# ScalarE's rounding of a tile ahead of the exponential two tiles further on, in the memory turns of a language-model tower

**Trace summary.** One profiled execution on the slowest core, in us unless ns is written; L12 is line 12 of the kernel. 1 busy time (PEld: TensorE's weight loads), 2 busy tenths in 40 slices (PEclk: granted clock), 3 DMA queues, 4 the chain that ended last, 5 costly groups with the idle time before them and its releaser, 6 DMA issues. The chain is left out here.

```text
span 798.4 us, 14382 instructions; the slowest of 8 cores (790.9 to 798.4 us)
## 1 busy us (share of the span) xinstructions
PE 764.0 (96%) x4150; PEld 531.3 (67%) x4150; DVE 693.0 (87%) x2015; ACT 658.4 (82%) x1352; POOL 598.8 (75%) x692
## 2 busy tenths in 40 slices
PE   7988889999999999999999999999999999998978
PEld 5937556767676767666767666766666767676554
DVE  6886799999999999989999999999999998665564
ACT  6532689999999999989999999999999999994553
POOL 0542599888888888888888888888898888872700
PEclk9998899999999999999999999999999999999999
DMA  8300000020002000200020002000200000000000
GB/s 217 131 1 1 1 1 0 1 106 1 2 1 106 2 0 2 106 2 0 2 105 2 2 1 105 2 1 2 105 1 1 1 1 1 1 1 1 1 2 13
DMA packets 5079, 20.64 MB, mean 26 GB/s; under 512 B 2577, under 2 KB 3160, under 8 KB 3946
## 3 DMA queue, kind: packets, MB, share of 16 engines
q1 hardware_dynamic: 5002, 19.73, 7.3%
HBM read 19.46 MB, written 0.26 MB: 25 GB/s over the span
## 5 line engine op out<-in xcount | busy, mean ns | idle before, releaser
L972 POOL TENSOR_TENSOR k_wlow<-k_w,k_whigh 128x512 fp32r<-128x512 f32 x384 | 496.0, 1317 | 76.4 <-ACT k_whigh L1261 76.2
L1451 DVE SCALAR_TENSOR_TENSOR k_w<-bank,k_ew 128x512 f32<-128x512 f32 x512 | 345.9, 680 | 27.7 <-PE bank L1058 12.2
L1257 ACT ACTIVATE k_ew<-bank 128x512 f32<-128x512 f32 x512 | 302.9, 604 | 13.8 <-PE bank L1027 12.8
L1261 ACT ACTIVATE k_whigh<-k_w 128x512 fp32r<-128x512 f32 x384 | 244.6, 637 | 36.1 <-DVE k_w L1451 34.2
L1050 PE MATMUL bank<-k_whigh,k_thigh 128*128 128x512 f32 x384 | 215.8, 562 | 2.9 <-ACT k_kvs L1273 2.9
L1027 PE MATMUL bank<-k_pieces,k_sel 128*128 128x512 f16 x512 | 197.0, 386 | 3.9 <-DVE k_w L1451 3.6
L1058 PE MATMUL bank<-k_wlow,k_thigh 128*128 128x512 f32 x384 | 154.8, 403 | 0.0
L1055 PE MATMUL bank<-k_whigh,k_tlow 128*128 128x512 f32 x384 | 154.1, 401 | 0.0
L1053 PE MATMUL bank<-k_w,k_table 128*128 128x512 f32 x256 | 133.4, 603 | 0.0
L1027 PEld LDWEIGHTS bank<-k_pieces,k_sel 128*128 128x128 f16 x512 | 53.7, 105 | 85.3 <-issue 47.8
L1050 PEld LDWEIGHTS bank<-k_whigh,k_thigh 128*128 128x128 f32 x384 | 74.7, 195 | 25.3 <-issue 16.7
(11 more groups left out here) (302 smaller groups left out, 1103.0 us busy)
## 6 DMA issues: line engine op xcount, KB each, us to landing
k_table<-in_table SPq DMA_DIRECT2D x8, 2048.0 KB, 8.4
k_sel<-in_pair_sel SPq DMA_DIRECT2D x1, 512.0 KB
wtab<-in_w_tables SPq DMA_DIRECT2D x1, 288.0 KB, 3.0
bxcx<-in_ssm_bc SPq DMA_DIRECT2D x1, 256.0 KB, 4.1
wk<-in_wq_pk_keys SPq DMA_DIRECT2D x1, 256.0 KB, 6.4
e_w<-in_w SPq DMA_DIRECT2D x1, 256.0 KB
e_pick<-in_expert_pairs SPq DMA_DIRECT2D x1, 256.0 KB
out<-h SPq DMA_DIRECT2D x2, 128.0 KB, 2.0
```

The costliest lines, as they stand in the source:

```text
L972: G.tensor_tensor(wlow[:, r, :], wt[:, r, :], whigh[:, r, :].bitcast(F32), ALU.subtract).then_inc(s["wlow"], 1)
L1257: A.activation(ew[:, g % 4, :], Z[g % 4][:], ACT.Exp).then_inc(s["exp"], 1)
L1261: A.activation(whigh[:, g % RING, :], wt[:, g % RING, :], ACT.Copy).then_inc(s["whigh"], 1)
L1451: V.scalar_tensor_tensor(wt[:, g % RING, :], Z[g % 4][:], -SHIFT, ew[:, g % 4, :], ALU.is_ge, ALU.mult).then_inc(s["weight"], 1)
```

**Old kernel.**

- time, median of 3 runs: 798.98 us (798.74 to 801.06)
- the profiled execution: 800.19 us, span of its slowest core 798.4 us
- TensorE (PE) busy: 764.0 us, 96%
- VectorE (DVE) busy: 693.0 us, 87%
- ScalarE (ACT) busy: 658.4 us, 82%
- GpSimd (POOL) busy: 598.8 us, 75%
- exponentials, L1257: 512, mean 604 ns
- roundings, L1261: 384, mean 637 ns
- weights on VectorE, L1451: 512, mean 680 ns
- remainders on GpSimd, L972: 384, mean 1317 ns

**Computes.**

```python
sim = jnp.einsum('pbnhd,pkhd->pbnhk', q, pk_keys)
scores, idx = jax.lax.top_k(sim, 16)
score = (scores[0][..., :, None] + scores[1][..., None, :]).reshape(b, n, 8, 256)
final_scores, pk_idx = jax.lax.top_k(score, 16)
final_scores = softmax(final_scores)
k = jnp.einsum('bnhk,bnhkd->bnhd', final_scores, keys_table[ind])
v = jnp.einsum('bnhk,bnhkd->bnhd', final_scores, values_table[ind])
sim = where(causal, jnp.einsum('bihd,bjhd->bhij', q, k), neg)
out = jnp.einsum('bhij,bjhd->bhid', softmax(sim), v)
return out.transpose(0, 2, 1, 3).reshape(b, n, 512) @ Wo
```

**Modification.** In each step of a memory turn ScalarE's list ended with the exponential of tile g+2, in step 4 the copy of the sum, and the rounding of tile g. Now the rounding stands ahead of the other two. Both still wait for the same semaphores, and no other engine's list is touched. Steps without a rounding (each fourth one) stay as they are.

```diff
@@ -1333,12 +1333,12 @@
                             high(n + 1)
                         if jp in (25, 27):
                             copy_pieces(n + 1, (jp - 25) // 2)
+                    if split(jp) and jp not in VECTOR_HIGH:
+                        high_weights(g)
                     if g + AHEAD - 1 < N * JT:
                         exps(g + AHEAD - 1)
                     if jp == LAG and m >= 0:
                         copy_kv(m)
-                    if split(jp) and jp not in VECTOR_HIGH:
-                        high_weights(g)
             zr_copy(N - 1)
             copy_kv(N - 1)
             for it in reversed(range(TT)):
```

**Predicted.** The prediction took TensorE to bound the kernel, busy 98.56 of 100 us in the memory turns. Two thirds of the copy's 16 us delay, 10.5 us, added to 799 us gave 809.5 us, range 800 to 819 us.

**Effect.** The kernel now needs 1.9% more time.

The changed kernel takes 815.12 us (median of 4, 814.36 to 815.7) against 799.42 us of the kernel before (median of 4, 798.74 to 801.06). The ratio is 1.0194, with a 95% interval of 1.0178 to 1.021: 15.7 us slower. In some executions the cores of one die run at a lower granted clock and the time is longer; the ratios in this document leave those executions out, the medians do not, so the ratios decide.

The account below looks back on a forecast made before the run.

Parts of the forecast that it names:

- TensorE sets the pace: In the memory turns TensorE is busy 98.56 of 100 us, so only waits taken from or added to it count.
- The dear place is the start of a turn, where the copy stands: Tile 4 of each turn: TensorE's next sum must wait for ScalarE's copy, already 7.4 us in 15 turns.
- The delay of the copy: At tile 4 the copy starts at about 372.7 instead of 371.63, some 1.05 us later; fifteen turns make 16 us.
- Two thirds of the delay reach the end: Later TensorE waits in the turn may shrink, so of 16 us only two thirds, 10.5 us, were counted.
- A small cost of later exponentials: Later exponentials can hold up VectorE's weights, for which pair scores already wait 29.8 us; unsized, kept for the range.
- Nothing from the earlier rounding: Earlier rounding helps GpSimd, but TensorE needs its remainder only four tiles later, so no gain was counted.
- The strongest argument for the other side: Rounding fills ScalarE's idle time, later weight waits absorb the late copy and shrink 3 us: about 796 us; faster, chance 0.08.

**Why the prediction was right in its mechanism, and what it sized too small.**

The forecast was 809.5 us, 10.5 us more than before, with a range of 800 to 819 us. The kernel took 815.12 us, 15.7 us more: the sum lacked the third of the delay that it had counted as given back.

The main cause of the measured outcome: in step 4 of each turn ScalarE copies the finished sum out of its bank, the next turn's first product on TensorE waits for that copy, and the change puts a rounding, which itself waits for VectorE, and an exponential ahead of it. TensorE's wait grew from 2.9 to 18.7 us, by 15.8 us, and the kernel became 15.7 us slower (799.42 to 815.12 us, ratio 1.0194). With the swap in that one step alone the kernel took 813.48 us; with that one step put back and all others swapped it took 800.98 us. With the copy put ahead of both the rounding and the exponential, all swaps kept, TensorE's wait for it was 2.9 us and the kernel took 802.61 us.

- **TensorE sets the pace: right.** Waits of the other engines grew by far more in sum (ScalarE's for weights from 34.2 to 69.1 us). With the old order put back in step 4 alone, 56.4 us of that wait remained, and the kernel was only 0.19% slower (0.04% to 0.33%).
- **The dear place is the start of a turn, where the copy stands: right.** TensorE's wait for the copy comes 15 times in the trace after, with 18.7 us in all. The 7.4 us that the prediction gave as TensorE's wait before were those of its weight loads; its matmuls waited 2.9 us. The sum went by the delay and did not use them.
- **The delay of the copy, 1.05 us a turn and 16 us in 15 turns: right.** It was added up from VectorE's end of tile 4's weights, a rounding slot and an exponential slot. In the trace after, the weights end at 375.23, the rounding starts at 375.26, the exponential at 375.80 and the copy at 376.28: 1.05 us after the weights, where 1.0 was counted. Against the end of the sum that it copies, it started 1.14 us behind in place of 0.04. TensorE's wait grew by 15.8 us, 1.05 us a turn. With the copy moved behind the rounding alone, in the old order of the rest, about half of the delay was expected, and TensorE waited 11.5 us and the kernel took 807.18 us.
- **Two thirds of the delay reach the end: this step missed, and nearly all of it did.** "I count two thirds, 10.5 us" was a guess, argued from waits of TensorE later in the turn that could shrink. From the end of the first turn's sum to the last copy, in the median of the cores, 15.3 of the 15.8 us of added wait got through, and 8.0 of 8.6 us with the copy behind the rounding alone. The row that looked like slack, the pair scores' wait for weights, did fall, from 29.8 to 19.5 us. But that row counts the idle time of TensorE's weight loads, much of which lies under a running matmul. TensorE's own idle time ahead of the pair scores was 3.9 us before and 2.0 us after on the slowest core, and 3.1 and 2.8 us in the median of the cores, so there was little to take back. The prediction had named a reason against giving back, that VectorE soon needs a buffer that the stalled product holds, and then counted a third as given back all the same. The traces fit that reason: VectorE's wait for products at L1058 rose from 12.2 to 26.8 us. No run with more buffers tests it.
- **A small cost of later exponentials, kept for the range: small it was, but its path isn't shown.** With all steps but step 4 swapped the kernel lost 0.19%, about 1.5 us. The cost did not come through the pair scores' wait, as the prediction thought: that was 26.8 us in this run, under the 29.8 us of before. Nor are the turns of its trace longer: from the end of the first sum to the last copy they took 594.3 us against 595.3 us. No run shows where the 0.19% comes from.
- **Nothing from the earlier rounding: right.** GpSimd's wait for roundings did not fall but rose, from 76.2 to 88.6 us. The rise belongs to the late copy: the wait was 90.3 us with step 4 alone swapped and 77.6 us with all the others swapped. GpSimd could not gain, as a rounding cannot start before its weights are there: it was put first in the list, and it waited.

The strongest argument for the other side was that ScalarE's idle time takes up the shift and the kernel even gains 3 us. In the steps without the copy it holds nearly, with a loss of 0.19% and no gain; in the step with the copy it does not hold.

The Trainium skill, "PSUM — Partial Sum Buffer", section "Engine vs sequencer instructions", says that ScalarE's queue is strictly first in, first out, and that matmuls start in program order. The trace agrees: the sum was complete at 375.14, and the copy started at 376.28, behind an instruction that sat idle for 0.51 us.

**What to carry to other kernels.**

On an in-order engine, look among the instructions that a swap delays for the one that the engine setting the pace waits for, and price that one; the swap's other places can be left for the range. When work that may have to wait is put ahead of it, price the wait too: here the delay was the lag of the weights plus two slots of about 0.5 us, not one slot. Before part of a stall is counted as given back, take the idle time that could shrink from the matmuls, not from the weight loads that they overlap: here 15.3 of 15.8 us got through. And when a stretch is measured by its own events, ask whether the first and the last of them were delayed: from copy to copy one of the 15 delays was missing.

**What the runs showed of the hardware that was not expected.**

The copy itself became a little shorter when it came later: median 597 ns in the kernel before, 588 ns in the kernel after and 580 ns with the copy behind the rounding alone. No run tells why. It is worth under 0.02 us a turn.
